# Graph steps: target and source dot products of a gate made apart, at other places in VectorE's order

**Profiler page.** How to read it: one execution, slowest core, us unless ns; L and a number is a source line. 1 busy time by engine, 2 the same in 40 slices (tenths; PEclk the granted TensorE clock), 3 DMA queues, 4 the chain that set the end, 5 groups by cost and what they waited for, 6 DMA issues and landing times.

```text
span 1167.2 us, 16993 instructions
## 1 busy us (share of the span) xinstructions
PE 1122.2 (96%) x5812; PEld 875.2 (75%) x5812; DVE 732.0 (63%) x1469; ACT 538.2 (46%) x1038; POOL 423.9 (36%) x394
## 2 busy tenths in 40 slices
PE   5999999999999899999999999999999999999997
PEld 3666555655577455577778777778999998999997
DVE  6888777866589777765684865846432447542222
ACT  8766666622068411353453544537543425443310
POOL 2133333482166011264353353564333322333331
PEclk9999999999999999999999999999999999999999
DMA  9100101152053300010000000010122221222225
GB/s 237 53 1 1 36 1 37 55 143 53 11 147 110 99 1 1 19 54 1 1 18 1 0 1 0 1 37 19 46 81 72 72 71 57 73 75 82 78 94 156
DMA packets 20576, 61.13 MB, mean 52 GB/s; under 512 B 2638, under 2 KB 6287, under 8 KB 20503
## 3 DMA queue, kind: packets, MB, share of 16 engines
q1 hardware_dynamic: 20503, 60.18, 17.3%
HBM read 55.06 MB, written 5.12 MB: 52 GB/s over the span
## 4 chain that ended last, share of the span: by engine, by line
PE 64%; issue 20%; DVE 7%; POOL 6%; ACT 2%; DMA 0%; POOLq 0%; SPq 0%; DVEq 0%; ACTq 0%
PE ps L1685 14%; PE ps L1634 14%; PE ps L1499 8%; PE ps L1553 6%; PE ps L1433 6%; PE ps L1417 4%; POOL m_lo L551 3%; PE ps L1445 3%; PE ps L1452 3%; POOL w_lo L556 3%; PE ps L1544 2%; PE ps L1530 1%; PE ps L1406 1%; DVE arena_high L614 1%; PE ps L1419 1%
## 5 line engine op out<-in xcount | busy, mean ns | idle before, releaser
L1685 PE MATMUL ps<-x_hi,w_hi 128*128 128x314 f32 (+1 forms) x736 | 227.6, 309 | 2.7 <-POOL w_lo L556 2.5
L1685 PE MATMUL ps<-x_hi,w_lo 128*128 128x314 f32 (+1 forms) x736 | 225.8, 307 | 0.0
L1685 PE MATMUL ps<-x_lo,w_hi 128*128 128x314 f32 (+1 forms) x736 | 225.5, 306 | 0.0
L556 POOL TENSOR_TENSOR w_lo<-w_raw,w_hi 128x1024 fp32r<-128x1024 f32 x48 | 115.0, 2395 | 238.2 <-ACT w_hi L1250 234.8
L551 POOL TENSOR_TENSOR m_lo<-m_scratch,m_hi 125x500 fp32r<-125x500 f32 (+1 forms) x120 | 132.8, 1116 | 155.7 <-ACT m_hi L1259 155.6
L1634 PE MATMUL ps<-g_hi,m_hi 125*125 125x512 f32 x400 | 160.5, 401 | 7.3 <-POOL m_lo L551 7.3
L1634 PE MATMUL ps<-g_lo,m_hi 125*125 125x512 f32 x400 | 158.9, 397 | 0.0
L1634 PE MATMUL ps<-g_hi,m_lo 125*125 125x512 f32 x400 | 158.4, 396 | 0.0
L1685 PEld LDWEIGHTS ps<-x_hi,w_hi 128*128 128x128 f32 x736 | 138.8, 189 | 3.3 <-issue 2.7
L1685 PEld LDWEIGHTS ps<-x_lo,w_hi 128*128 128x128 f32 x736 | 139.0, 189 | 0.0
L1685 PEld LDWEIGHTS ps<-x_hi,w_lo 128*128 128x128 f32 x736 | 138.8, 189 | 0.0
(11 more groups left out here) (184 smaller groups left out, 1928.3 us busy)
## 6 DMA issues: line engine op xcount, KB each, us to landing
w_raw<-in_W_ffn SPq DMA_DIRECT2D x48, 512.0 KB, 3.5
arena_high<-in_x SPq DMA_DIRECT2D x10, 448.0 KB
arena_high<-in_rhs SPq DMA_DIRECT2D x8, 512.0 KB, 3.6
arena_low<-in_rhs SPq DMA_DIRECT2D x8, 512.0 KB, 4.0
arena_low<-in_x SPq DMA_DIRECT2D x7, 448.0 KB
out_x<-arena_low SPq DMA_DIRECT2D x1, 2240.0 KB
arena_low<-in_W SPq DMA_DIRECT2D x1, 2048.0 KB, 8.4
arena_high<-in_wenc_t SPq DMA_DIRECT2D x4, 500.0 KB, 10.1
```

The source lines that it names most:

```text
L556: pool.tensor_tensor(w_lo[b][:], w_raw[raw][:], w_hi[b][:].bitcast(F32), ALU.subtract).then_inc(w_lo_set, 1)
L1685: last = pe.matmul(bank(2 * b + g, cn, 128), lhs[w_at][:, w], rhs_s[operand][:, k, c0:c0 + cn], start=(k == 0 and j == 0), stop=(k == KD - ...
```

**Starting point.**

| | before |
|---|---|
| time, median of 3 (lowest to highest) | 1168.84 us (1168.33 to 1169.54) |
| time of the profiled execution | 1168.96 us |
| span of the profile | 1167.2 us |
| TensorE busy | 1122.2 us (96%) |
| VectorE busy | 732.0 us (63%) |
| ScalarE busy | 538.2 us (46%) |
| GpSimd busy | 423.9 us (36%) |
| the step products (L1634), first to last start | 502.9 to 806.5 us |
| dot products (L843), first to last start | 411.0 to 740.2 us |

**Task.**

```python
x1 = emotions_feat @ W1 + b1                 # 1250 x 512
for k in range(4):
    Wi, Wj = Wg[k, :512], Wg[k, 512:]
    x_i, x_j = gnn[col], gnn[row]            # target and source of each of 20,000 edges
    alpha = tanh(x_i @ Wi + x_j @ Wj + bg[k])
    msg = norm[:, None] * alpha * x_j
    gnn = gnn + segment_sum(msg, col)
return concatenate([x1, gnn], axis=1)
```

**Patch.** The two dot products of a tile, so far made as a pair, become two functions with a semaphore each. Group 0 keeps its place: all eight after part 14 of the step before. The source dot products of tiles 4 to 7 move to parts 25 to 28 of the step before, behind the new state of group 1; those of tiles 8 and 9 are made after part 3, behind the new state of group 2. The target dot products of tiles 4 to 9 are made one each in parts 5 to 10, and the diagonals of a group follow its last one. TensorE makes the target row of group 1 ahead of part 8 (before: part 5) and that of group 2 ahead of part 14 (before: part 12). In the last step the first two feed-forward weight blocks are split on ScalarE in parts 12 and 14 (before: 11 and 13), and their low halves on GpSimd in parts 13 and 21 (before: 12 and 15).

```diff
-ROW_AT = [5, 2, 1]
+ROW_AT = [8, 4, 1]
+TARGET_AT = {5: 4, 6: 5, 7: 6, 8: 7, 9: 8, 10: 9}
+SOURCE_AT = {25: 4, 26: 5, 27: 6, 28: 7}
...
-HI_AT = {11: 0, 13: 1}
-LO_AT = {12: 0, 15: 1}
+HI_AT = {12: 0, 14: 1}
+LO_AT = {13: 0, 21: 1}
...
-            def dot_products(gt, k, t):
-
-                for i, (dot, junk) in enumerate(((dot_a, tmp[0]), (dot_b, tmp[1]))):
-                    dve.tensor_tensor_reduce(junk, gt, wg_row[k % 2][:, i * H:(i + 1) * H], 1.0, 0.0,
-                                             ALU.mult, ALU.add, dot[0:TN, t:t + 1]).then_inc(dots, 1)
+            def target_dot(k, t):
+
+                if k or t:
+                    dve.wait_ge(target_dots, k * NT + t)
+                dve.tensor_tensor_reduce(tmp[0], state[:, t, :], wg_row[k % 2][:, 0:H], 1.0, 0.0, ALU.mult, ALU.add,
+                                         dot_a[0:TN, t:t + 1]).then_inc(target_dots, 1)
+
+            def source_dot(k, t):
+                if k or t:
+                    dve.wait_ge(source_dots, k * NT + t)
+                dve.tensor_tensor_reduce(tmp[1], state[:, t, :], wg_row[k % 2][:, H:2 * H], 1.0, 0.0, ALU.mult, ALU.add,
+                                         dot_b[0:TN, t:t + 1]).then_inc(source_dots, 1)
...
-            def next_inputs(k, g):
-                t0, cnt = GROUPS[g]
-                if k + 1 < STEPS:
-                    dve.wait_ge(ld_wg[(k + 1) % 2], LANDED * ((k + 1) // 2 + 1))
-                    for t in range(t0, t0 + cnt):
-                        next_dots(k, t)
-                    bias_and_diag(k + 1, t0, cnt)
+            def next_inputs(k):
+
+                if k == STEPS:
+                    return
+                dve.wait_ge(ld_wg[k % 2], LANDED * (k // 2 + 1))
+                t0, cnt = GROUPS[0]
+                for t in range(t0, t0 + cnt):
+                    dve.wait_ge(g_out, (k - 1) * NT + t + 1)
+                    target_dot(k, t)
+                    source_dot(k, t)
+                biases(k, t0, cnt)
+                diagonals(k, t0, cnt)
...
                     if p == STEP_AHEAD - 1 and k:
                         new_state(k - 1, 2)
-                        next_inputs(k - 1, 1)
-                    if p == STEP_AHEAD:
-                        if k:
-                            next_inputs(k - 1, 2)
-                        else:
-                            bias_and_diag(0, *GROUPS[2])
+                        for t in range(GROUPS[2][0], NT):
+                            dve.wait_ge(g_out, (k - 1) * NT + t + 1)
+                            source_dot(k, t)
+                        biases(k, *GROUPS[2])
+                    if p == STEP_AHEAD and k == 0:
+                        biases(0, *GROUPS[2])
+                        diagonals(0, *GROUPS[2])
+                    if k and p in TARGET_AT:
+                        target_dot(k, TARGET_AT[p])
+                        for group in GROUPS[1:]:
+                            if TARGET_AT[p] == sum(group) - 1:
+                                diagonals(k, *group)
                     if p == NT + RING - 1:
                         new_state(k, 0)
-                        next_inputs(k, 0)
+                        next_inputs(k + 1)
                     if p == 2 * NT + RING - 1:
                         new_state(k, 1)
+                    if k + 1 < STEPS and p in SOURCE_AT:
+                        dve.wait_ge(g_out, k * NT + SOURCE_AT[p] + 1)
+                        source_dot(k + 1, SOURCE_AT[p])
+                        if SOURCE_AT[p] == sum(GROUPS[1]) - 1:
+                            biases(k + 1, *GROUPS[1])
```

More of the change, by code:

```diff
@@ L366, in build @@
         int_mm, int_scaled, x2_ready = sem("int_mm"), sem("int_scaled"), sem("x2_ready")
-        g0_mm, g0_out, g0_added, dots = sem("g0_mm"), sem("g0_out"), sem("g0_added"), sem("dots")
+        g0_mm, g0_out, g0_added = sem("g0_mm"), sem("g0_out"), sem("g0_added")
+        target_dots, source_dots = sem("target_dots"), sem("source_dots")
         bias_set, diag_set, a_row, tanh_out = sem("bias_set"), sem("diag_set"), sem("a_row"), sem("tanh_out")
@@ L456, in _ @@
             for k in range(2, STEPS):
-                sp.wait_ge(dots, 2 * NT * (k - 1))
+                sp.wait_ge(target_dots, NT * (k - 1))
+                sp.wait_ge(source_dots, NT * (k - 1))
                 move_rows(sp, wg_row[k % 2], Wg[k].partition_broadcast(TN), ld_wg[k % 2])
@@ L836, in _ @@
                 dve.reciprocal(linv[0:TN, t:t + 1], lscale[0:TN, t:t + 1]).then_inc(q_step, 1)
-            def dot_products(gt, k, t):
-                for i, (dot, junk) in enumerate(((dot_a, tmp[0]), (dot_b, tmp[1]))):
-                    dve.tensor_tensor_reduce(junk, gt, wg_row[k % 2][:, i * H:(i + 1) * H], 1.0, 0.0,
-                                             ALU.mult, ALU.add, dot[0:TN, t:t + 1]).then_inc(dots, 1)
+            def target_dot(k, t):
[8 more added lines that the diff above has]
+                                         dot_b[0:TN, t:t + 1]).then_inc(source_dots, 1)
             def integer_tile(t):
                 if t > 2:
-                    dve.wait_ge(dots, 2 * t - 4)
+                    dve.wait_ge(target_dots, t - 2)
+                    dve.wait_ge(source_dots, t - 2)
                 for h in range(2):
@@ L877, in input_dots, with biases, diagonals @@
                 dve.wait_ge(x2_ready, 2 * min(t + 3, NT))
[L878 to L883, removed]
+                target_dot(0, t)
+                source_dot(0, t)
+            def biases(k, t0, cnt):
+                dve.wait_ge(source_dots, NT * k + t0 + cnt)
                 dve.tensor_scalar(bias_b[0:TN, k * NT + t0:k * NT + t0 + cnt], dot_b[0:TN, t0:t0 + cnt], bg_row[0:TN, k:k + 1], None,
                                   ALU.add).then_inc(bias_set, 1)
+            def diagonals(k, t0, cnt):
+                dve.wait_ge(target_dots, NT * k + t0 + cnt)
                 for t in range(t0, t0 + cnt):
@@ L946, in _ @@
                 if t == 6:
-                    bias_and_diag(0, *GROUPS[0])
-            bias_and_diag(0, *GROUPS[1])
+                    biases(0, *GROUPS[0])
+                    diagonals(0, *GROUPS[0])
+            biases(0, *GROUPS[1])
+            diagonals(0, *GROUPS[1])
             for p in range(GROUND):
@@ L1243, in high_weights @@
                 if i < 2:
-                    act.wait_ge(dots, 2 * NT * STEPS)
+                    act.wait_ge(target_dots, NT * STEPS)
+                    act.wait_ge(source_dots, NT * STEPS)
                 elif i == 2:
```

**Estimate beforehand.** The prediction took TensorE's 1,200 float32 products to bound the graph steps, except at three step boundaries. It summed 1168.84 - 9.9 (boundary waits) + 1.4 (short waits) = 1160.3 us, range 1157.3 to 1165.5 us.

**Effect.** The kernel needs nearly the same time, 0.43% more.

The changed kernel takes 1174.11 us (median of 5, 1170.33 to 1175.26) against 1168.84 us for the kernel before: a ratio of 1.0043, 95% interval 1.0029 to 1.0058. The change makes the kernel slower by about 5 us.

The account below looks back on a forecast made before the run.

Parts of the forecast that it names:

- TensorE loses time only at the step boundaries: Graph steps: TensorE's 1,200 float32 products bound them, except at three step boundaries, each losing 3.3 us to the bias wait.
- 9.9 us from the pitch of the steps: Three boundaries: 75.4 us a step measured against 72.1 us of products; nearly all of the 9.9 us should go.
- The later row costs little: Group 1's row at part 8: tanh, high and low half, 2.5 us, and hand-overs must fit within TensorE's 2.8 us a part.
- the 1.4 us in all that were allowed: Parts 9 and 10 behind the later row: allowance of 1.4 us in all for short waits, added to the forecast time.
- the hand-over behind the row: ScalarE and GpSimd at part 9: high half queued behind the tanh needing the row, 0.65 + 0.61 + 1.24 = 2.5 us.
- the strongest way to the other side: Late row and VectorE dot products stall TensorE some 3.5 us in each of four steps, 14 us against 9.9; slower 0.08.

**Why the prediction was wrong.**

A graph step is 30 parts here: ten source tiles for each of three groups of target tiles, group 1 being parts 10 to 19. ScalarE makes a part's tanh from a target row, which TensorE makes once for a group ("the row" below is that of group 1), and a bias; VectorE multiplies by the counts, ScalarE takes the high half, GpSimd the low half, and TensorE's products then need both. ScalarE issues the tanh of a part ahead of the high half of the part before it. VectorE also makes the new state of each finished group, and the dot products from which rows and biases come.

The main cause of the outcome is the later target row of group 1, made ahead of part 8 instead of part 5. It brings TensorE four new stalls of 2.06 us at part 9, one in each step, and with the late dot product of tile 9 two waits for the new state of group 0 (3.4 us together in the profile). With the row ahead of part 7 and everything else of the change kept, the kernel took 1162.31 us, a ratio of 0.9954 (0.9937 to 0.9971) to the kernel before; with the late row alone put into the kernel before, it took 1183.24 us, 1.0124 (1.0107 to 1.0140). The change as it stands took 1174.11 against 1168.84 us, where 1160.3 us, with a range of 1157.3 to 1165.5 us, had been forecast.

- **TensorE loses time only at the step boundaries, because the tanh of part 4 waits for a bias behind eight dot products: right.** TensorE's five waits for low halves at parts 3 and 5, 7.3 us, are all gone after the change, and that tanh no longer waits. The prediction counted 9.9 us from the pitch of the steps, 3.3 us a boundary; the profile shows these waits and one stretch at half clock (granted clock 0.50) behind the last of them, 7.3 + 1.6 = 8.9 us. The 3.3 us were read at the first two boundaries; that the third, with one wait of 1.77 us and that stretch in place of two waits, came to as much was luck. With the row ahead of part 7 the products of the four steps span 296.9 us (499.6 to 796.5) in the profiled execution, against 303.6 before.
- **The later row costs little, since tanh, high half and low half, 2.5 us, fit within the 2.8 us that TensorE takes for a part: wrong, and this is the step that failed.** The queue was seen rightly: the high half of part 9 stands behind the tanh that needs the row. What was wrong is when TensorE needs part 9. It takes the last two source tiles target by target, so part 9 is due after three products, 0.69 us, and not after the twelve of a whole part. In place of the 1.4 us in all that were allowed, the stalls at part 9 and the waits for the state took 7.6 + 3.4 = 11.0 us. Nine products' time, 2.1 us, separates a hidden hand-over from a stall in every step.
- **The prediction weighed the hand-over behind the row alone; it did not look at the new state of group 0.** VectorE makes that state behind part 14, from the PSUM bank that the first product of group 1 writes next, so that product waits for it. The late row starts the tanh of part 10 late, and behind that come five parts, and in steps 1 to 3 the dot product of tile 9 and two diagonals: 8.08 us from tanh to state in step 2. When the high half of part 9 was made ahead of the row, the stall there vanished, and TensorE waited 9.2 us for the state instead (1171.43 us), 0.83 us of it in step 0, where no dot product stands in part 10. When the dot products were moved one part up, the wait for the state vanished and the four stalls stayed at 7.6 us (1171.53 us). These two times and the 1174.11 us of the change have overlapping intervals, so the waits show this and the times don't. The two waits lie one behind the other, and the first hides part of the second.
- **That the late row and the dot products on VectorE stall TensorE some 3.5 us in each of four steps, named as the strongest way to the other side, ending at about 1173 us: that is in the main what happened,** at 3.4 to 4.4 us a step: 2.06 + 1.38 in step 2 and 2.06 + 2.33 in step 3 from start to start, and in steps 0 and 1 2.06 us and a stretch at half clock of about 1.6 us. In those two steps it was the clock and not the dot products that added to the stall. The prediction gave 8 in 100 to a slower kernel.
- **What remains of the gain.** Against the 8.5 us that the prediction left after its allowance, the row at part 7 brought 6.2 us (1168.51 to 1162.31). Its profiled execution (1158.95 us) still shows 2.7 us of waits for the state, so 8.9 - 2.7 = 6.2 us of waits and half clock went; the rest of the 10.0 us by which that span is shorter than before lies mostly ahead of the steps, whose first product starts 3.3 us earlier, and isn't explained. That the dot product in part 10 causes the waits for the state there too was not tried; step 0, which has none there, shows no such wait.

**What to carry to other kernels.**

Before a producer is moved later, look up the consumer's real order of use around the new place: the slack is the time to the first use of the first item queued behind it, not the time of an average piece of work. Then follow everything that is queued behind the moved item on each in-order engine (here the high half on ScalarE, and the new state on VectorE), and ask of each what the bottleneck needs it for; removing one stall may only uncover the next. When a table of waits shows the same total before and after, look at where the waits lie: here 7.3 us at one place were removed and 7.6 us made at another.

**What the runs showed of the hardware.**

- A wait of under 2 us on TensorE can cost nearly twice its length. After the 1.90 us wait of step 0 in the kernel after, eight products ran at a granted clock of 0.50 (1.2 GHz), some 1.6 us more; after waits of 1.89 us in steps 2 and 3 of the same execution none did. In the kernel before with the late row such stretches followed five of its ten waits for low halves, in steps 0, 1 and 2. All twelve stretches at half clock that the six profiles show among the step products come behind a wait of TensorE, while other waits of the same length have none behind them. So the same stall has two prices. Of the five executions of the changed kernel the fastest, 1170.33 us, had the highest mean clock, 0.994, and the others, 1173.84 to 1175.26 us, 0.990 to 0.992.
- A dot product took 1.70 us on VectorE at 678.99 us, while GpSimd's low halves ran from 678.90 us on, and 0.68 us at the same place of step 2 in the kernel with the high half of part 9 ahead, where GpSimd was idle until the dot product had ended. The Trainium skill, "SBUF — State Buffer", section "Who interferes with whom", says that a VectorE instruction with two SBUF inputs and a GpSimd instruction that reads SBUF contend for a port, and that the later one waits. The trace agrees in direction: 1.0 us longer beside GpSimd. The product with the counts, whose one input is in PSUM, stayed at 0.68 us beside GpSimd's low halves too (at 684.04 us, while these ran from 683.48 us on).
